# Bias of LSTM layer 0 as a row of the normalised input, and a new order of TensorE's and VectorE's work

### What does this kernel compute?

```python
h = concat(cls, patches @ W.T + b, txt)                 # 2 x 3649 x 128
h = h + lstm1(lstm0(layernorm(h)))                      # this part is changed
h = h + moe(layernorm(h))
# one LSTM layer; masked steps (input row all zero) carry h and c through
xz = x @ W + b
z = xz[t] + h @ U;  i, f, g, o = split(z)
c = sigmoid(f) * c + sigmoid(i) * tanh(g)
h = sigmoid(o) * tanh(c)
```

### Which lines change?

Layer 0's bias no longer has products of its own where no token is masked (`plain`). Row 0 of the high half of the normalised input XN is set to 1 and of its low half to 0; row 0 of W0 becomes b0, and all other rows of W0 have row 0 of W0 subtracted (in code: b0 is loaded over row 0, and a copy of row 0 on all partitions, zeroed on partition 0, is subtracted). In `lstms`, X and Y keep their 48 recurrent products per exact step and take 24 input products in place of 32. TensorE now finishes all products of X before the low half of X meets Y. On VectorE, in exact steps, cell X stands ahead of forget Y, and both wholes stand ahead of both low halves.

```diff
-        biasf = sb("biasf", [1, NCOL])
-        bparts = sb("bparts", [1, 2, NCOL], F16)
+        biasf = sb("biasf", [1, 4 * H1])
+        bparts = sb("bparts", [1, 2, 4 * H1], F16)
+        zeroth = sb("zeroth", [P, 4 * H0])
...
-        HIGH_AT = (1 - EMBED, 3 - EMBED, SPLIT_AT - 2, SPLIT_AT - 1)
+        HIGH_AT = (2 - EMBED, 3 - EMBED, SPLIT_AT - 2, SPLIT_AT - 1)
...
             piece(0)
-            sp.dma_start(biasf[0:1, 0:4 * H0], b0.rearrange("(a n) -> a n", a=1)).then_inc(bias_loaded, 16)
-            sp.dma_start(biasf[0:1, 4 * H0:], b1.rearrange("(a n) -> a n", a=1)).then_inc(bias_loaded, 16)
+            sp.dma_start(biasf[:, :], b1.rearrange("(a n) -> a n", a=1)).then_inc(bias_loaded, 16)
...
             weight(0)
+            sp.dma_start(zeroth[:, :], W0[0:1, :].to_broadcast([P, 4 * H0])).then_inc(zeroth_in, 16)
             weight(1)
             piece(1)
+            sp.wait_ge(lstm_in[0], 16)
+            sp.dma_start(full[0][0:1, 0, :], b0.rearrange("(a n) -> a n", a=1)).then_inc(b0_in, 16)
             sp.wait_ge(bias_low, 1)
             sp.wait_ge(bw_done, 5)
-            sp.dma_start(bw[1:2, :], bparts[:, 0, :]).then_inc(bw_in, 16)
-            sp.dma_start(bw[2:3, :], bparts[:, 1, :]).then_inc(bw_in, 16)
+            sp.dma_start(bw[1:2, 4 * H0:], bparts[:, 0, :]).then_inc(bw_in, 16)
+            sp.dma_start(bw[2:3, 4 * H0:], bparts[:, 1, :]).then_inc(bw_in, 16)
             for k in range(2, len(CUTS)):
...
                 pool.memset(bw[0:1, base + n:base + 2 * n], SAT).then_inc(bw_done, 1)
+            pool.memset(ones[:, :], 1.0).then_inc(ones_done, 1)
             a, b = CUTS[2]
             pool.memset(pat[:, a * NC:b * NC], 0.0).then_inc(pat_zero, 1)
-            pool.wait_ge(consts_done, 5)
+            pool.wait_ge(zeroth_in, 16)
+            pool.memset(zeroth[0:1, :], 0.0).then_inc(zeroth_zero, 1)
+            pool.wait_ge(consts_done, 4)
...
+            def one_row(i):
...
+                pool.wait_ge(low_done, i + 1)
+                pool.memset(XN[0:1, 0, cols(i)], 1.0)
+                pool.memset(XN[0:1, 1, cols(i)], 0.0).then_inc(row_done, 1)
...
                     .then_inc(rstd_done, 1)
+                if i >= 2:
+                    one_row(i - 2)
                 if i < 2:
...
                     pool.memset(pick[0:1, :], 1.0).then_inc(pool_done, 1)
+            one_row(NG - 2)
+            one_row(NG - 1)
...
             pe.wait_ge(ident_done, 2)
-            pe.wait_ge(consts_done, 5)
+            pe.wait_ge(consts_done, 4)
...
                         pe.wait_ge(w_high, 2)
-                    pe.wait_ge(high_done, group(s + 1) + 1)
+                    pe.wait_ge(row_done, group(s + 1) + 1)
                     pe.wait_ge(dead_done, group(s + 1) + 1)
...
         def _(act):
-            act.wait_ge(consts_done, 5)
+            act.wait_ge(consts_done, 4)
             nc.scalar.activation(table[:, :], eps[:, :], ACT.Sigmoid)
-            act.wait_ge(bias_loaded, 32)
+            act.wait_ge(bias_loaded, 16)
             nc.scalar.activation(bparts[:, 0, :], biasf[:, :], ACT.Copy, scale=WSCALE).then_inc(bias_high, 1)
...
             def split_high(k):
-                act.wait_ge(lstm_in[k], 16)
+                if k == 0:
+                    act.wait_ge(less_zeroth, 1)
+                else:
+                    act.wait_ge(lstm_in[k], 16)
                 nc.scalar.activation(pairs[k][1][:, 0, :, :], full[k], ACT.Copy, scale=WSCALE).then_inc(w_high, 1)
...
                                            op0=ALU.mult, op1=ALU.subtract).then_inc(bias_low, 1)
...
+            def differences():
...
+                dve.wait_ge(lstm_in[0], 16)
+                dve.wait_ge(b0_in, 16)
+                dve.wait_ge(zeroth_zero, 1)
+                nc.vector.tensor_tensor(full[0][:, 0, :], full[0][:, 0, :], zeroth[:, :], ALU.subtract)\
+                    .then_inc(less_zeroth, 1)
...
                     aggregate(s + STATS)
+                if s == -EMBED:
+                    differences()
                 if 0 <= s - SPLIT_AT < len(LOWS):
...
                 return pe.matmul(out, weights, moving, start=start, stop=stop, skip_group_check=True)
...
-            def project(c, j):
+            def project(c, j, plain):
...
                 base, size, unit = (4 * H0, H1, 0) if c == Z else (0, H0, c * P)
...
                     col = GATES[g] * size + unit
                     out = z(c, j)[:, g, :]
-                    product(out, bw[:, base + col:base + col + P], RHS[:, at], start=g == 0)
+                    begin = g == 0
+                    if c == Z or not plain:
+                        product(out, bw[:, base + col:base + col + P], RHS[:, at], start=begin)
+                        begin = False
                     for wp, mp in TERMS:
                         for k in range(2 if c == Z else 1):
                             weights, moving = (w1, hist[:, k, mp, (j + 1) % RING, :]) if c == Z else (w0, XN[:, mp, at])
-                            product(out, weights[:, wp, k, col:col + P], moving)
+                            product(out, weights[:, wp, k, col:col + P], moving, start=begin)
+                            begin = False
...
             def recur(c, j, k, part, full):
...
                         if full:
                             recur(Y, j, X, 0, full)
+                            wait(high_ready[Y], j - a)
+                            recur(X, j, Y, 0, full)
                             wait(low_ready[X], nlow)
                             recur(X, j, X, 1, full)
+                            wait(low_ready[Y], nlow)
+                            recur(X, j, Y, 1, full).then_inc(input_ready[X], 1)
                             recur(Y, j, X, 1, full)
-                        wait(high_ready[Y], j - a)
-                        mm = recur(X, j, Y, 0, full)
-                        if full:
-                            wait(low_ready[Y], nlow)
-                            mm = recur(X, j, Y, 1, full)
-                        mm.then_inc(input_ready[X], 1)
-                        if not full:
+                        else:
+                            wait(high_ready[Y], j - a)
+                            recur(X, j, Y, 0, full).then_inc(input_ready[X], 1)
                             recur(Y, j, X, 0, full)
                         mm = recur(Y, j, Y, 0, full)
...
                         low(Z, t - 1)
                     if j is not None:
                         admit(X, j)
-                        forget(Y, j)
                         if j >= exact:
                             cell(X, j)
+                        forget(Y, j)
                         admit(Y, j)
                         if j < exact:
                             cell(X, j)
...
                         high(X, j)
                         whole(X, j)
                         high(Y, j)
+                        whole(Y, j)
                         low(X, j)
-                        whole(Y, j)
                         low(Y, j)
                         for h in halves(number, j):
                             f, hi, lo = half_chunk(h)
```

More of the change, by code:

```diff
@@ L175, in first_pass @@
         rhs_ones = sem("rhs_ones")
+        ones_done = sem("ones_done")
+        zeroth_in = sem("zeroth_in")
+        b0_in = sem("b0_in")
+        zeroth_zero = sem("zeroth_zero")
+        less_zeroth = sem("less_zeroth")
+        row_done = sem("row_done")
         zeroed = sem("a_zeroed")
@@ L357, in count @@
                 n = width(i)
+                if i == 0:
+                    pe.wait_ge(ones_done, 1)
                 pe.wait_ge(live_done, i + 1)
@@ L471, in _ @@
             nc.vector.memset(zeros, 0.0).then_inc(consts_done, 1)
-            nc.vector.memset(ones[:, :], 1.0).then_inc(consts_done, 1)
             nc.vector.memset(RHS[:, :], 1.0).then_inc(rhs_ones, 1)
@@ L585, in _ @@
             dve.wait_ge(begun_done, 2)
-    assert begun_done.num - weights_in.num + 1 == 72
+    assert begun_done.num - weights_in.num + 1 == 78
     return range(weights_in.num, begun_done.num + 1)
@@ L817, in one_pass @@
                     if j is not None and j + 1 < L:
-                        project(X, j + 1)
-                        project(Y, j + 1)
+                        project(X, j + 1, plain)
+                        project(Y, j + 1, plain)
                     if t is not None:
-                        project(Z, t)
+                        project(Z, t, plain)
                         wait(high_ready[Z], t - az)
@@ L828, in one_pass @@
                 for c in (X, Y):
-                    project(c, next_a)
+                    project(c, next_a, plain)
                 if last:
@@ L839, in all_passes @@
                 for c in (X, Y):
-                    project(c, WARM[1][0])
+                    project(c, WARM[1][0], plain)
                 for number, (a, exact, az) in enumerate(WARM[1:], 1):
```

### What does the profiler show before the change?

One profiled execution on the slowest core, in us unless ns is written; L12 is line 12 of the kernel. 1 busy time (PEld: TensorE's weight loads), 2 busy tenths in 40 slices (PEclk: granted clock), 3 DMA queues, 4 the chain that ended last, 5 costly groups with the idle time before them and its releaser, 6 DMA issues. The chain is left out here.

```text
span 1460.7 us, 81565 instructions; the slowest of 8 cores (1454.8 to 1460.7 us)
## 1 busy us (share of the span) xinstructions
PE 1278.4 (88%) x33871; PEld 1231.6 (84%) x33871; DVE 1192.2 (82%) x6218; ACT 979.1 (67%) x4679; POOL 103.4 (7%) x238
## 2 busy tenths in 40 slices
PE   4577767588888999989999999999757999999998
PEld 4477656488788899979999999999756999999997
DVE  6588855499877788878888888888859999999998
ACT  4588755466544555545555555555459999999997
POOL 4233200000000000000000000000001111111100
PEclk9799966799999999999999999999979999999999
DMA  8200000232300000000000000000014000000000
GB/s 155 62 7 7 4 2 2 75 90 90 98 4 4 4 5 5 5 4 5 5 5 5 5 5 5 5 5 5 4 32 121 6 6 3 6 6 6 5 3 5
DMA packets 36731, 32.00 MB, mean 22 GB/s; under 512 B 3129, under 2 KB 31239, under 8 KB 36301
## 3 DMA queue, kind: packets, MB, share of 16 engines
q1 hardware_dynamic: 36350, 26.66, 7.2%
HBM read 25.70 MB, written 0.95 MB: 18 GB/s over the span
## 5 line engine op out<-in xcount | busy, mean ns | idle before, releaser
L758 PE MATMUL zX<-hist,u 128*128 128x64 f16 x5376 | 259.9, 194 | 39.2 <-DVE hist L961 34.3
L1426 ACT ACTIVATE hid<-pH,b1c 128x115 f32<-128x115 f32 x1024 | 273.6, 364 | 14.1 <-PE pH L1354 10.5
L758 PE MATMUL zY<-hist,u 128*128 128x64 f16 x5376 | 261.8, 194 | 0.1
L758 PEld LDWEIGHTS zX<-hist,u 128*128 128x128 f16 x5376 | 202.2, 98 | 49.1 <-DVE hist L961 42.9
L758 PEld LDWEIGHTS zY<-hist,u 128*128 128x128 f16 x5376 | 204.7, 98 | 0.2 <-issue 0.2
L1603 DVE TENSOR_TENSOR hidp<-hid,hidp 128x460 f16<-128x460 f32 x256 | 161.2, 630 | 8.7 <-ACT hidp L1431 8.0
L758 PE MATMUL zZ<-hist,w 128*128 128x64 f16 x3720 | 147.7, 193 | 0.0
L758 PE MATMUL zX<-XN,w 128*128 128x64 f16 x2772 | 140.9, 194 | 3.2 <-issue 3.2
L758 PE MATMUL zY<-XN,w 128*128 128x64 f16 x2772 | 140.6, 194 | 0.9 <-issue 0.9
L970 DVE TENSOR_TENSOR hist<-state,hist 128x64 f16<-128x64 f32 x599 | 132.5, 221 | 8.0 <-issue 0.3
L758 PE MATMUL zX<-RHS,bw 128*128 128x64 f16 x924 | 127.1, 194 | 10.0 <-issue 10.0
(11 more groups left out here) (229 smaller groups left out, 3574.7 us busy)
## 6 DMA issues: line engine op xcount, KB each, us to landing
stage<-in_L_ffn_W SPq DMA_DIRECT2D x32, 512.0 KB, 4.2
own<-x SPq DMA_DIRECT2D x115, 4.0 KB
room<-in_rows SPq DMA_DIRECT2D x2, 800.0 KB
room<-in_rows SPq DMA_DIRECT2D x4, 384.0 KB
stage<-in_L_attn_W SPq DMA_DIRECT2D x2, 512.0 KB, 7.5
stage<-in_L_attn_U SPq DMA_DIRECT2D x1, 1024.0 KB, 9.0
room<-in_patches SPq DMA_DIRECT2D x1, 612.5 KB
room<-in_rows SPq DMA_DIRECT2D x4, 128.0 KB
```

The costliest lines, as they stand in the source:

```text
L758: return pe.matmul(out, weights, moving, start=start, stop=stop, skip_group_check=True)
L1426: ins = nc.scalar.activation(hid[:, n % DEPTH, c, :], pH[n % DEPTH][:, c * TT:(c + 1) * TT], ACT.Relu, bias=b1c[:, n, c:c + 1])
```

### How long did it take before?

| | |
|---|---|
| median of 3 runs | 1464.58 us (1462.51 to 1507.04) |
| the profiled execution, its own time | 1462.79 us |
| its span, slowest core | 1460.7 us (the others 1454.8 to 1459.7) |
| mean granted TensorE clock of that core | 0.956 |

### What did the forecast say?

It took a VectorE-ScalarE ring of 3.50 us to bound steps with Z, and a ring through TensorE to bound X and Y alone. Sum: 1464.6 - 8 + 3 - 1 = 1458 us, 8 times in 10 between 1436 and 1467.

### What happened to the run time?

Run time went down by 0.79%.

The changed kernel takes 1452.14 us (median of 4 runs, 1449.88 to 1453.72). Against the kernel before the ratio is 0.9921, with a 95% interval of 0.9893 to 0.9949: about 11.6 us less of 1464.6. Some executions, of any of these kernels, are disturbed and longer; all times from here on are of undisturbed ones, and where too few of these exist no interval is given. The profiled execution took 1449.88 us, its span on the slowest core (core 2) is 1448.0 us.

What follows compares the result with a forecast made beforehand.

Steps and rivals of the forecast that it cites:

- the 3 us for the start: At the start: loading another 512 KB at 155 GB/s and VectorE's wait for b0 were to lose 3 us.
- 8 us for X and Y alone: Layer 0 without layer 1: the new order shortens a step from 3.02 to 2.89-2.91 us, 0.12 x 67 steps saved.
- 1 us more: Only in the final sum: a further 1 us subtracted, with no place or reason given.
- this ring: Steps of X and Y without Z: the 3.02 us chain passes through TensorE, which waits 0.45 us for X's high half.
- the removed bias products give nothing: Steps with Z: dropping eight products, 0.235 us a step, only gives TensorE idle time; 36 us if they counted, not expected.
- a ring of VectorE and ScalarE: Steps with Z: closed chain without TensorE, 3.50 us; only gap 0.39 us, for ScalarE's tanh; stays 3.50 or 3.51 us.
- The steps with Z: Layer 1 beside layer 0, about 154 steps: gain 0, within 2 us.

### Why was the prediction right in its main mechanism and too small in its gain?

Layer 0 is held as two chains, X and Y, layer 1 as a third, Z. Each state is kept as a whole f32 value and a high and a low f16 half, all made on VectorE. A step is one token of the chains that run, and a ring is a closed chain of waits, from an instruction to the same one a step later.

**The main cause.** The kernel became 11.6 us faster mainly because a step in which X and Y run alone, 67 times over, fell from 3.02 to 2.87 us: 8.8 of the 10.5 us by which the cores' median span fell. This is the work of the new order: with the new orders and the bias products kept the kernel took 1450.6 us, with the bias row alone 1462.5 us, where the kernel before took 1462.5 us in the same session and the whole change 1452.1 us in an earlier one.

**Failed: the 3 us for the start.** The prediction subtracted 8 us for X and Y alone, added 3 us at the start for another 512 KB to load and for VectorE's wait for b0, took off 1 us more with no term named for it, and so forecast a gain of 6.6 us, a little over half of what came. The largest error is the 3 us: they cost nothing. The recurrence does start later, with its first cells at 25.7 to 27.7 us over the cores against 24.6 to 24.7. But the first pass ends at 260.3 us against 260.6 us, medians over the cores, and at 260.6 us with the bias row alone, which starts late too. Between them VectorE waits for ScalarE, and ScalarE for a store of x (`own`) out of the buffer that it must fill again; on core 7, after:

```profile
48.37 0.27 ACT L454 COPY x<-pE 128x128 f32<-128x128 f32 x1 [12.62 <-DMA own<-x]
48.67 0.29 DVE L528 BATCH_NORM_STATS2 stats<-x 128x6 f32<-128x128 f32 x1 [12.35 <-ACT x L454]
```

and before:

```profile
49.40 0.27 ACT L425 COPY x<-pE 128x128 f32<-128x128 f32 x1 [16.51 <-DMA own<-x]
49.70 0.29 DVE L492 BATCH_NORM_STATS2 stats<-x 128x6 f32<-128x128 f32 x1 [16.23 <-ACT x L425]
```

Over the cores the wait was 15.5 to 17.1 us long and ended at 49.3 to 50.2 us; now it is 12.4 to 17.9 us and ends at 48.7 to 52.2 us. On five cores it swallows the whole delay. On the other three it ends 1.5 to 2.5 us later than before, and these cores end the first pass 0.2 to 0.9 us later, within the spread of the others (2.9 us earlier to 1.0 us later). The prediction had looked only at the stretch up to the first step, not at the next wait behind it.

**Right in kind, too small in size: X and Y alone.** The prediction had this ring pass through TensorE and took 0.12 us x 67 = 8 us for the new order. The step became 2.87 us, 0.15 us less. From the rows: the high half of X comes 1.07 us after forget X in place of 1.10, and TensorE's last products for Y begin 1.01 us after its first product of the step in place of 1.12; the links from there to ScalarE's gates of X and on to the next forget X are the same within 0.01 us. The prediction gives only its sum of 2.89 to 2.91 us and not the links, so which of them was 0.03 us too long stays open. Two things worked against each other. Cell X moved 0.09 us ahead (0.49 to 0.40 us after forget X), as forecast, but its high half only 0.03 us, since it now stands right behind cell Y in VectorE's order. And 67 x 0.15 would be 10 us: the stage gave 8.8 us because five of the eight cores had, at one and the same place, a single step of 3.9 to 5.3 us, three of them with another of 3.6 us behind it. The three cores without it spent 192.3 to 192.7 us on the 67 steps, where the median core spent 202.6 before. On core 2 TensorE stood still for 2.3 us in the long step, waiting for nothing that the profile shows, and then had a granted clock of 0.52 for 2.3 us in the next (399.0 to 401.3 us), the 1.2 GHz level in place of the 2.4 GHz of the 1.00 granted ahead of it. What stopped it isn't shown.

**Right for this change: the removed bias products give nothing.** The prediction said that TensorE, though it looks full in the steps with Z, isn't what holds them, since a ring of VectorE and ScalarE closes on itself in 3.50 us without it. With 112 products in place of 120 the step stayed at 3.50 us. That the ring is real shows in VectorE's order moving it by the size of the links: with forget Y put back ahead of cell X the step fell to 3.38 us and the kernel to 1439.05 us; with the low half of X put back ahead of the whole of Y it rose to 3.63 us and 1478.74 us. The prediction's reading of the ring was not exact: it has two waits for ScalarE's tanh and not one, of cell Y as well as of cell Z, and forget Y came 0.26 us later where 0.1 was forecast; cell Y and its high half, which the ring goes through, came 0.12 us later, about as forecast.

But TensorE was full too. At 29.2 ns a product, 120 of them take 3.50 us, the same as the ring, and 112 take 3.27 us. So the step of 3.38 us, which is shorter than 3.50, is open only to a kernel without the eight products: by this estimate the same exchange on VectorE with all 120 kept would leave the step at 3.50 us. That kernel wasn't run. If it holds, two limits of the same size stood side by side, and moving either alone gives nothing.

The Trainium skill, "Perfetto Trace Analysis", section "Identifying the Most-Contended Engine", judges TensorE's headroom by its matmul rate and the busy share of its weight loads, and says of the most-contended engine: "Optimize this engine first." By that, TensorE was the engine to cut: in the full pass before, its weight loads were busy 298.3 of 300 us and VectorE 253.4 (in this row of 300 us come TensorE's products, its weight loads, VectorE, ScalarE and GpSimd, then the granted clock):

```profile
700.00:1000.00 300.00, 299.18 (x10203) 298.27 (x10200) 253.39 (x1615) 176.15 (x1020) 0.00 (x0) 1.00 0.02 5
```

The measurement differs for the first cut: 7% fewer products gave 0.0 us a step. With them gone, an exchange of two instructions on the less busy VectorE gave 0.12 us a step.

**Small and open: the full pass.** The steps with Z were forecast at no change within 2 us. The full pass gave 1.8 us (417.4 to 415.6), as it did with the orders alone (2.0 us, to 415.4), and 1.2 us with the bias row alone (416.2). The usual step is 3.50 us in all of them; the difference lies mostly in single longer steps. Before, 10 to 19 of 114 steps took over 3.53 us and added 2.0 to 4.0 us, after 8 or 9, adding 2.0 to 2.4 us. Before, TensorE's 3.504 us stood level with the ring's 3.50, so that a hitch of either might hold the other; but the orders alone keep TensorE at that and still gave as much. The cause stays open.

**Why the parts need each other.** In X and Y alone, TensorE's new order by itself gives 3.07 us a step and VectorE's by itself 3.20 us, both slower than the old 3.02 us; together 2.87 us. (Both were run with the bias row in, which by itself leaves the step at 3.02 us.) Doing all products of X first makes Y's gates 0.12 us later, which cell X must not stand behind; and making the low half of X later is harmless only when no product for X's gates waits early for it. VectorE works in program order in all these traces: an instruction whose inputs are ready stands behind one whose inputs aren't. (The Trainium skill, "TensorE: Matmul & The Clock Gate", section "Architectural detail: the array is 16× 32×32, not 1× 128×128", calls the queues of ScalarE and VectorE strict FIFO, and the traces agree: where all products of X come first, cell X starts 0.61 us after forget X when it stands behind forget Y, and 0.40 us after it when it stands ahead.)

### What carries over to other kernels?

A busy engine is not yet the limit, and not yet free of blame: look for a closed chain of waits from an instruction to its next occurrence, add its links, and compare the sum with the busy engine's own work per step. Where both are 3.50 us, as here, the cut of the one showed nothing, and the 3.38 us of the other is, by the estimate above, open only with that cut. Before an order is exchanged, add the ring again for each stage that shares the code: the exchange of cell X and forget Y that gives 0.09 us a step where X and Y run alone (2.96 to 2.87 us) costs 0.12 us a step where Z runs beside them, and there are more than twice as many of those (155 against 67). And a delay is only a cost if no later wait swallows it; look at the next long wait behind it before it is put in the sum.

### What did the runs show of the hardware?

VectorE's spacing for 128 x 64 operations is very regular, 0.13 to 0.15 us to an independent follower and 0.25 to 0.27 us to one that needs the result, though one instruction is shown as 0.22 us long; from the start of a cell sum it is 0.26 us to ScalarE's tanh and 0.36 us more to VectorE's product with it. Sums of these spacings gave four of the new steps to within 0.02 us (3.38 us expected and 3.37 to 3.38 read with forget Y put back ahead of cell X, and 2.95 and 2.96 in X and Y alone; 3.62 and 3.63 with the low half of X put back; 3.21 and 3.20 with the old order of products). A fifth, with both old orders on VectorE, came out at 3.07 us for an expected 2.95, since a link had been left out. TensorE's products of 64 columns with a weight load each follow at 29.2 ns (12 in 0.35 us) at the granted clock of 1.00, but a single one is drawn 0.19 us long. So TensorE's row shows 98.0% busy (293.98 of 300 us) for the changed kernel even with a hole of 0.18 us in the weight loads of each step: the tail of the product drawn last covers most of the hole, and the row of the weight loads, 283.73 us, shows it better.
